# One kernel, three edits: joined masks in sparse attention, a new order of its steps, and a routing stage that ranks its first batch ahead

## What was changed

In the head loop, the causal mask of the far scores, which was one 128-column product behind each head's score, becomes one product for all heads of a chunk; in the key-major scores the mask product goes behind the scores in every form, again once for all heads of the bank. Nine products that nothing reads, of 384 columns, stand ahead of the wait for the query halves of the first `near` step of a pass (`near.4.0`). ORDER is another sequence of the same 283 steps; only a part is shown. In the last stage, statistics are taken for batch 0 first and then for the other three, the first batch's transposes precede the wait for the constants, and the steps of the batches are interleaved anew; 45 idle-filling products become 16, and 90 become 12, which now wait for all scatters. The token loads of the experts go one at a time. Two more holds, of 30 and 45 products, are dropped in earlier stages.

```diff
@@ -1060,7 +1060,6 @@
 
-                hold_clock(nc, P[7], ident, 30)
                 scores(0)
@@ -1197,6 +1196,7 @@
         of = lambda b: slice(b * NT, (b + 1) * NT)
+        part = lambda h: slice(h * NT, TT if h else NT)
 
@@ -1221,11 +1221,17 @@
                 sp.wait_ge(s["scattered"], 16 * TT)
-                for e in range(E3):
+                def load_tokens(e):
                     sp.dma_start(XB[:, e, :, :], slots[e * CAP:(e + 1) * CAP, :].rearrange("(t p) c -> p t c", p=128))\
                         .then_inc(x_ld[e], 16)
+
+                for e in range(3):
+                    load_tokens(e)
+                    sp.wait_ge(x_ld[e], 16)
                 for e in range(2, E3):
                     load_weights(e)
+                    if e + 1 < E3:
+                        load_tokens(e + 1)
                 for e in range(E3):
@@ -1315,18 +1321,24 @@
 
+                hold_clock(nc, P[7], ident, 16)
+                turn_batch(0)
                 pe.wait_ge(s["ld"], 96)
                 pe.wait_ge(s["one"], 1)
-                hold_clock(nc, P[7], ident, 45)
-                for b in range(B):
-                    turn_batch(b)
-                    if b == B - 1:
-                        ranks(0)
-                    logits(b)
-                for b in range(1, B):
-                    ranks(b)
+                logits(0)
+                turn_batch(1)
+                ranks(0)
+                logits(1)
+                turn_batch(2)
+                logits(2)
+                turn_batch(3)
+                ranks(1)
+                logits(3)
+                ranks(2)
+                ranks(3)
                 pe.wait_ge(s["slot_ready"], B)
-                hold_clock(nc, P[7], ident, 90)
+                pe.wait_ge(s["scattered"], 16 * TT)
+                hold_clock(nc, P[4], ident, 12)
                 turn_tokens(0)
@@ -1345,22 +1357,34 @@
 
-                for h in range(2):
+                def root(h):
                     act.wait_ge(s["var"], h + 1)
-                    half = slice(h * TT // 2, (h + 1) * TT // 2)
-                    nc.scalar.activation(deviation[:, half], va[:, half], ACT.Sqrt).then_inc(s["std"], 1)
-                    for b in (2 * h, 2 * h + 1):
-                        nc.scalar.activation(XA[:, of(b), C:2 * C], T[:, of(b), :], ACT.Copy).then_inc(s["beside"], 1)
-                for b in range(B):
+                    nc.scalar.activation(deviation[:, part(h)], va[:, part(h)], ACT.Sqrt).then_inc(s["std"], 1)
+
+                def keep_beside(b):
+                    nc.scalar.activation(XA[:, of(b), C:2 * C], T[:, of(b), :], ACT.Copy).then_inc(s["beside"], 1)
+
+                def keep_turned(b):
                     for h in range(2):
...
                         nc.scalar.activation(XC[:, b % 2, h * HALF:(h + 1) * HALF], P[h], ACT.Copy).then_inc(s["xc_ready"], 1)
-                    if b > 1:
-                        exponentials(b - 2)
-                exponentials(B - 2)
-                exponentials(B - 1)
+
+                root(0)
+                keep_beside(0)
+                keep_turned(0)
+                root(1)
+                exponentials(0)
+                keep_turned(1)
+                keep_beside(1)
+                keep_turned(2)
+                exponentials(1)
+                keep_turned(3)
+                exponentials(2)
+                keep_beside(2)
+                exponentials(3)
+                keep_beside(3)
                 keep_tokens(0)
@@ -1379,12 +1403,14 @@
 
+                def moments(b):
+                    for t in range(b * NT, (b + 1) * NT):
+                        ins = nc.vector.bn_stats(st[:, t, :], T[:, t, :])
+                    return ins
+
                 def statistics(h):
 
-                    half = slice(h * TT // 2, (h + 1) * TT // 2)
-                    for t in range(half.start, half.stop):
-                        ins = nc.vector.bn_stats(st[:, t, :], T[:, t, :])
-                    ins.then_inc(s["stat"], 1)
+                    half = part(h)
                     dve.wait_ge(s["stat"], h * 3 + 1)
@@ -1398,11 +1424,10 @@
                 def normalise(b):
-                    if b % 2 == 0:
-                        half = slice(b * NT, (b + 2) * NT)
-                        dve.wait_ge(s["std"], b // 2 + 1)
-                        nc.vector.reciprocal(inverse[:, half], deviation[:, half]).then_inc(s["inv"], 1)
-                        dve.wait_ge(s["inv"], b // 2 + 1)
+                    if b < 2:
+                        dve.wait_ge(s["std"], b + 1)
+                        nc.vector.reciprocal(inverse[:, part(b)], deviation[:, part(b)]).then_inc(s["inv"], 1)
+                        dve.wait_ge(s["inv"], b + 1)
                     for t in range(b * NT, (b + 1) * NT):
@@ -1477,18 +1502,22 @@
 
+                moments(0).then_inc(s["stat"], 1)
                 statistics(0)
+                moments(1)
+                normalise(0)
+                moments(2)
+                moments(3).then_inc(s["stat"], 1)
                 statistics(1)
-                normalise(0)
-                normalise(1)
                 dve.wait_ge(s["ld"], 96)
                 nc.vector.tensor_copy(XA[:, :, IDS].bitcast(U32), row_of[:, :])
+                shift(0)
+                normalise(1)
+                choose(0)
                 normalise(2)
-                shift(0)
+                place(0)
+                shift(1)
                 normalise(3)
-                choose(0)
-                shift(1)
-                place(0)
                 choose(1)
@@ -1833,76 +1861,76 @@
 
 
 ORDER = """
-wk tr.q2 tr.q3 split.tr.q2 split.tr.q3
+tr.q2 tr.q3
 score.4.0
-score.4.1 v.v1.0 near.4.0
+score.4.1 split.tr.q2 split.tr.q3 v.v1.0 near.4.0
 score.4.2
 score.4.3
...
-score.8.0 far.0.0 value.6.6 value.7.7 value.8.8 far.1.0 far.1.1
-score.9.0 far.2.0 far.2.1 far.2.2 turn.1.0 far.2.3
...
+score.8.0 ysum.1 split.k1.2 k1.3 split.k1.3
+score.9.0
+score.9.1
+score.10.0 far.0.0 far.1.0 far.1.1
+score.11.0
+score.11.1 far.2.0 far.2.1
...
@@ -2269,8 +2297,11 @@
                     made = {0: ("s", "w0", "q0"), 2: ("w1", "q1"), 4: ("q2",), 6: ("q3",)}[i] if h == 0 and i % 2 == 0 else ()
-                    after(pe, q, at, bank_free(key, q), *(("reduced", ("split", "tr", g)) for g in made))
                     bank, k0, w = ring(key), max(0, i - 1) * 128, 256 if i else 128
+                    after(pe, q, at, bank_free(key, q))
+                    if i == 4 and h == 0:
+                        keep_clock(9, bank)
+                    after(pe, q, at, *(("reduced", ("split", "tr", g)) for g in made))
                     c, qh = h * SPAN, QH[:, h, i * 128:(i + 1) * 128]
@@ -2289,10 +2320,11 @@
                         last = nc.tensor.matmul(bank[:, m * w:(m + 1) * w], QH[:, h0 + m, i * 128:(i + 1) * 128],
-                                                K1[:, h0 + m, c0:c0 + w], start=True, stop=not diagonal)
-                        if diagonal:
-                            last = nc.tensor.matmul(bank[:, (m + 1) * w - 128:(m + 1) * w], identb[:, :], masks[:, 0, :],
-                                                    start=False, stop=True)
+                                                K1[:, h0 + m, c0:c0 + w], start=m == 0, stop=not diagonal and m == heads - 1)
+                    if diagonal:
+                        ends = bank[:, 0:heads * w].rearrange("p (m w) -> p m w", m=heads)[:, :, w - 128:w]
+                        last = nc.tensor.matmul(ends, identb[:, :], masks[:, 0, None, :].broadcast_to([128, heads, 128]),
+                                                start=False, stop=True)
                     last.then_inc(s["filled"], 1)
@@ -2319,18 +2351,17 @@
                     by_heads = turning(key)[:, 0:each * w].rearrange("p (m w) -> p m w", m=each)
-                    whole, diagonal = mask is not None and (x != 0 or w == 128), mask is not None and x == 0 and w > 128
-                    if whole:
-                        add = turned[:, mask:mask + w // 128, :].rearrange("p a n -> p (a n)")
-                        nc.tensor.matmul(by_heads, identb[:, :], add[:, None, :].broadcast_to([128, each, w]), start=True, stop=False)
                     for m in range(each):
...
                         out = turning(key)[:, m * w:(m + 1) * w]
-                        nc.tensor.matmul(out, keys[x][:, h, c:c + 128], QH[:, h, start:start + w], start=not whole, stop=False)
+                        nc.tensor.matmul(out, keys[x][:, h, c:c + 128], QH[:, h, start:start + w], start=m == 0, stop=False)
                         last = nc.tensor.matmul(out, upper[x][0:DH + ROWS, h, c:c + 128], QL[0:DH + ROWS, h, start:start + w],
-                                                start=False, stop=not diagonal and (not whole or m == each - 1))
-                        if diagonal:
-                            last = nc.tensor.matmul(out[:, 0:128], identb[:, :], turned[:, mask, :], start=False, stop=True)
```

(73 more changed lines are left out.)

## The computation

```python
# sparse attention: 16 heads of 64, three branches, their sum gated
o1 = attn(q, k1, v1, causal)                # all earlier tokens
o2 = attn(q, ks, vs)                        # 256 selected tokens
o3 = attn(q, kw, vw, causal & (i - j < 64)) # a window
o = g0 * o1 + g1 * o2 + g2 * o3
x = x + o @ Wproj
# mixture of experts: 8 experts, one per token
logits = x @ gate_w + gate_b
idx = argmax(softmax(logits)); prb = its probability
pos = (cumsum(one_hot, axis=0) * one_hot).sum(-1) - 1
buf[idx, pos] = x                           # kept while pos < capacity
y = (relu(buf @ w1 + b1) @ w2 + b2)[idx, pos] * prb * kept
```

## Baseline

| what | value |
|---|---|
| median of three runs | 2758.36 us |
| profiled execution | 2755.48 us, span 2751.5 us |
| PE busy | 2476.1 us (90%) |
| DVE, ACT, POOL busy | 1885.7, 1462.4, 1309.9 us |
| granted TensorE clock, mean | 0.944 |
| PE busy in 2100 to 2400 us (head loop) | 291.13 us, clock 1.00 |
| PE busy in 2640 to 2751 us (experts) | 93.12 us, clock 0.94 |

### Profiler output for the unedited kernel

The page is one execution under the profiler, slowest core; times in us unless marked ns, Lnnn a source line. Parts: engine busy times, 40 slices in busy tenths (PEclk is TensorE's granted clock), DMA queues, the critical chain, the costliest instruction groups (busy, mean ns, idle before and its releaser), DMA issues. The chain is left out here.

```text
span 2751.5 us, 52837 instructions
## 1 busy us (share of the span) xinstructions
PE 2476.1 (90%) x17187; PEld 1731.3 (63%) x17187; DVE 1885.7 (69%) x3715; ACT 1462.4 (53%) x2524; POOL 1309.9 (48%) x884
## 2 busy tenths in 40 slices
PE   5599996765899999999999999999999999999777
PEld 3466664554566666666666666666666666666766
DVE  2767764667486776877767768677686776877526
ACT  1124553332366657666576665666666657666223
POOL 0213681000245637557375573664746647457235
PEclk8699998877999999999999999999999999999788
DMA  3003310011431121120211202122112121120242
GB/s 113 1 12 87 68 26 9 1 46 58 112 87 43 33 51 35 43 55 15 51 35 43 55 15 51 35 47 51 29 38 44 38 51 35 43 55 15 74 139 69
DMA packets 85079, 131.61 MB, mean 48 GB/s; under 512 B 16224, under 2 KB 60769, under 8 KB 84625
## 3 DMA queue, kind: packets, MB, share of 16 engines
q1 hardware_dynamic: 81328, 123.16, 17.7%
q0 software_dynamic: 3024, 7.43, 0.8%
q10 hardware_dynamic: 656, 0.09, 0.0%
HBM read 63.49 MB, written 20.79 MB: 31 GB/s over the span
## 5 line engine op out<-in xcount | busy, mean ns | idle before, releaser
L2467 ACT ACTIVATE a_PT<-PS 128x512 f32<-128x512 f32 (+1 forms) x1111 | 613.7, 586 | 343.0 <-PE PS L2330 235.5
L2188 POOL TENSOR_TENSOR a_KT<-a_PT 128x512 f32<-128x512 f32 (+2 forms) x179 | 418.5, 2353 | 466.0 <-ACT a_PT L2467 464.0
L2188 POOL TENSOR_TENSOR a_KT<-a_KT,a_PT 128x2048 f32<-128x2048 f32 (+3 forms) x128 | 391.8, 3061 | 8.8
L2536 DVE TENSOR_REDUCE a_NM<-PS 128x2 fp32r<-128x512 f32 x460 | 297.1, 687 | 120.2 <-PE PS L2280 116.5
L2329 PE MATMUL PS<-a_QH,a_KSW 128*128 128x256 f32 (+2 forms) x848 | 305.2, 379 | 7.1 <-ACT a_PT L2467 7.1
L2329 PE MATMUL PS<-a_QH,a_K 128*128 128x512 f32 (+3 forms) x768 | 306.9, 406 | 0.0
L2550 DVE TENSOR_REDUCE a_MX<-PS 128x1 f32<-128x512 f32 (+3 forms) x432 | 267.3, 665 | 39.2 <-PE PS L2291 21.2
L2330 PE MATMUL PS<-a_QL,a_K1B 76*128 76x512 f32 (+3 forms) x768 | 262.1, 348 | 0.0
L2291 PE MATMUL PS<-a_K,a_QH 128*128 128x512 f32 (+3 forms) x768 | 253.2, 397 | 0.0
L2277 PE MATMUL PS<-a_KSW,a_QH 128*128 128x512 f32 x460 | 196.2, 476 | 29.4 <-DVE a_QL L2520 29.4
L2523 DVE TENSOR_TENSOR a_KSW<-PS,a_KSW 64x512 fp32r<-64x512 f32 x170 | 117.2, 690 | 126.6 <-ACT a_KSW L2426 123.4
(11 more groups left out here) (437 smaller groups left out, 5573.1 us busy)
## 6 DMA issues: line engine op xcount, KB each, us to landing
a_KWB<-a_KSW SPq DMA_DIRECT2D x68, 256.0 KB, 3.3
a_K1B<-a_K SPq DMA_DIRECT2D x32, 512.0 KB, 5.3
a_XC<-latents SPq DMA_DIRECT2D x17, 512.0 KB, 3.9
a_CKS<-latents SPq DMA_DIRECT2D x17, 512.0 KB, 4.6
a_CF<-latents SPq DMA_DIRECT2D x17, 448.0 KB, 4.1
slots<-in_empty_slots SPq DMA_DIRECT2D x1, 5160.0 KB, 18.7
f_XB<-slots SPq DMA_DIRECT2D x8, 645.0 KB, 8.9
c_EX<-in_experts SPq DMA_DIRECT2D x1, 4608.0 KB, 17.3
```

The lines of the kernel that those rows point to most:

```text
L2188: nc.gpsimd.tensor_tensor(total, one_in, other_in, ALU.add).then_inc(s["added"], 1)
L2467: nc.scalar.activation(PT[:, to:to + width], turning(key)[:, 0:width], ACT.Exp).then_inc(s["taken"], 1)
L2536: ins = nc.vector.tensor_reduce(out, bank.rearrange("p (a n) -> p a n", a=2), AX.X, ALU.max, negate=True)
```

## Forecast, written ahead of the run

The prediction took TensorE's instruction stream to limit the head loop and a serial chain the last stage; 2758 - 10 (masks) - 2 - 12 (last stage) + 4 (lower clock and stalls) = 2738 us, range 2718 to 2757.

## Measured

New time over old: 0.9956, so close to no change.

The changed kernel takes 2749.91 us (median of 11 runs, 2737.94 to 2762.74) against 2763.33 us for 11 runs of the kernel before. The ratio is 0.9956, 95% interval 0.9939 to 0.9973: faster by 0.44%, about 12 us (the medians are 13.4 us apart). The direction was forecast; 20 us was the size forecast.

A forecast was written before the change was run, and what follows sets the result against it.

The forecast's parts named there:

- the loop 10 us shorter: Head loop: joined masks save some 0.6 us a pass, 10 us in sixteen passes.
- The last stage was said to gain 12 us: Last stage: with 16 idle-filling products and one batch's statistics, the first batch's ranks and scatters start about 12 us sooner.
- The fear of a lower clock in the first expert: Last stage: cutting the 90 products gives 2 us at most, and the clock may fall back in the first expert: nothing net.
- The joined masks give 0.6 us a pass: Head loop: fourteen 128-column products fewer a pass, columns kept, save some 0.6 us a pass.
- The unread products fit in the wait for the query halves and cost nothing: Head loop: nine 384-column products need 1.6 us and fit in a wait of 1.7 us each, costing nothing.
- The new order can take waits away, 0 to 5 us: Head loop: the new order can take at most the other waits; nothing to 5 us is counted for it.
- The strongest way to the other side: Head loop: unread products cost 1.6 us in each of 16 passes, new waits as much again; 2765 us; slower 0.09.
- The wait for the maxima was taken as 0.7 us each: Head loop: waits the new order could take, about 0.7 us each for the row maxima.
- At full clock they win nothing: Head loop: the nine unread products win nothing at full clock, as TensorE was read as running there.
- nothing to 3 us: Two earlier stages: removing their holds gains nothing to 3 us.
- The sum's 2 us: Whole kernel: the 2 us subtracted in the sum 2758 - 10 - 2 - 12 + 4, with no term named for it.

## Afterwards

### Why the prediction had the direction right and the size and the places wrong

**The outcome's main cause.** The kernel became faster by 12 us because its last stage became 20.5 us shorter (195.7 to 175.2 us from the end of the head loop) and two earlier stages about 5 us, and by no more because the head loop became longer, 1824.2 us instead of 1807.5. An undisturbed pass of it, one in which TensorE's clock did not fall, takes 0.91 us more, which is 14.5 us in sixteen; the forecast had the loop 10 us shorter. Nine products that nothing reads and the new order of steps are what made it longer. With the last stage changed alone the kernel fell by 0.48% (ratio 0.9952), as much as the whole change brought (0.9956). With the whole change but the old order of steps it fell by 1.0%.

**The last stage was said to gain 12 us; it gained 20.5.** The mechanism was the one forecast. Fewer idle-filling products and the statistics of one batch let TensorE transpose the first tokens 8.8 us after the end of the loop instead of 21.4, which is 12.6 us and the 12 forecast. The term was mis-sized because two more gains came on top. The first batch's ranks now follow the transposes of two batches and no longer of all four, and its first scatter starts 15.7 us after the first transpose instead of 21.3: 5.6 us. What the place of the ranks gives apart from VectorE's new sequence wasn't tested. The last of the 32 scatters moved by nearly as much as the first, 17.8 us. Cutting the 90 products to 12 gave another 2.7 us between the last scatter and the first expert. The fear of a lower clock in the first expert did not come true: behind the 12 products, in which it was 0.59, the clock was 1.00, and the experts took 95.5 us in both profiles. With the stage changed alone they took 100.8 us, TensorE waiting 6.1 us for ScalarE; why is open.

**"The joined masks give 0.6 us a pass": right in kind, and the size hangs on the order of steps.** Alone they made an undisturbed pass 112.26 us instead of 112.61, 0.35 us; with the unread products beside them, 0.34; with the new order, 0.76. Yet the kernel with the masks joined alone was not faster (ratio 1.0019): its clock fell at the begin of 12 of 16 passes. The mean granted clock of its ten runs is 0.936 at the median against 0.940 of the kernel before beside it, so this was no accident of one profile. Why the shorter pass has more falls is open.

**"The unread products fit in the wait for the query halves and cost nothing": this step failed.** The nine products whose results nothing reads sit behind a wait for their bank, and the bank comes free with the very event, the split of the transposed queries by VectorE, that the next step waits for. The trace has 1.27 us of idle time and then 1.34 us of unread products. They cost 0.56 us a pass, 9 us in all, and not 1.34, for the most part because they cover a later wait of 0.5 us for ScalarE. Taken out of the changed kernel, they gave back 13 us of the median; put into the kernel before alone, they cost 12 us (ratio 1.0043). The forecast compared a length (1.6 us) with another (1.7 us) and did not ask when the bank came free. Both profiles with a single stall of about 5 us, during which instructions were loaded anew, are of kernels with the unread products, but the third kernel that has them, the changed one with the old order, shows none; whether they have to do with it is open.

**"The new order can take waits away, 0 to 5 us": this step failed too, and it is the largest loss.** Alone it made the kernel 0.68% slower and an undisturbed pass 1.1 us longer; beside the rest of the change it costs 0.7 us a pass. It cut the wait for the query halves from 1.6 to 1.3 us but raised the wait for the row maxima from 0.8 to 1.5 us in every pass and added 0.2 us for GpSimd. Together TensorE's waits grew by 0.6 us a pass; the other half of the 1.1 was not located. With the old order put back, the changed kernel took 2734.27 us instead of 2749.91. The strongest way to the other side had named both losses, each at 1.6 us a pass, which is more than either came to; what kept the total on the faster side was the last stage. (The wait for the maxima was taken as 0.7 us each; its row, 5.5 us in 7, gives 0.8.)

**"At full clock they win nothing": wrong in its premise.** The clock was 1.00 in the stretch that the forecast read, 2100 to 2400 us of one profile. But in windows of 10 us it falls to 1.2 GHz at the begin of the first three passes of that profile and of the first six in another profile of the same loop, behind waits of 1.6 to 2.5 us. In two kernels with the new order falls come behind waits of 1.3 us. A pass with one such fall of 3.4 us is longer by 0.8 to 2.0 us. The Trainium skill, TensorE: Matmul & The Clock Gate, section "HAM oscillation — how this bites in real kernels", describes a loop whose waits throw the clock back in each round and which then pays for the change of clock again and again. The trace agrees in kind, though the waits here are for VectorE and that loop's for transfers: with the masks joined alone 12 of 16 passes paid, 27.3 us of lost work in all. Whether the unread products prevent falls isn't settled: with the old order and joined masks there were 12 falls without them and 3 with them, with the new order and joined masks 3 and 1, but in the kernel before 3 and 6 without and 6 with, and one profile each says little.

**The earlier stages** gained more than the "nothing to 3 us" forecast. From the start of the dense second layer to the start of the head stage (VectorE's first statistics to its first fill of a weight tile) three profiles without the 75 idle-filling products take 248.3 to 248.7 us, and five with them 252.1 to 255.1: they were worth about 5 us. The sum's 2 us (2758 - 10 - 2 - 12 + 4) are tied to no term, so what they stood for can't be checked.

### What to carry to other kernels

Work meant to fill a wait must be ready while the wait lasts: look at what its own output bank waits for, since a wait of its own on the same event turns filler into cost. Change the order of steps apart from everything else and measure it by itself, as a better stage elsewhere can hide a worse loop. Cut a long loop by a mark that recurs in each pass and read the clock in short windows; one time for the whole span hid a head loop longer by 16.7 us here. Compare passes that nothing disturbed: in two programs a single stall of 5 us would otherwise have passed for 0.3 us in each pass.

### What the runs showed of the hardware that was not expected

- TensorE's clock fell at the same place of the program in some passes and not in others. The same head loop lost 5.1 us of work in one run and 13.6 in another; the times of the kernel before spread from 2750 to 2777 us.
- A wait of 1.96 us, in a stretch of transposes and small products, was followed by 3.4 us at 1.2 GHz; the kernel before waited 1.64 us at the begin of another pass, and its clock stayed at 1.00. In two kernels with the new order, falls came behind waits of 1.3 us.
- In a loop that had run four passes (in another kernel, twelve) without loading code, TensorE stood still for 5.15 us (4.68 us), with transfers of instructions at its begin and behind it. In the changed kernel, 1195 to 1203 us:

```profile
q8 instruction: 3, 0.05, 3.5%
```

- VectorE stood idle for 13.43 us ahead of the last batch's placement in the kernel before, and 8.62 us in the changed kernel, while GpSimd issued scatters, though TensorE had made the ranks it needed 11 and 6 us before the idle time ended. What held it isn't shown; the profile names a transfer that had ended long before:

```profile
2632.38 0.23 DVE L1442 TENSOR_TENSOR f_A<-PS,f_OH 128x64 f32<-128x64 f32 x1 [13.43 <-DMA c_X<-in_x]
```
